# Indirect DMAs moved beside TensorE's work, paced by its products, with one looped expert body

## The chip, the cores and the metric

One core of one Trainium2 chip runs the whole program in one launch. The metric is the device time in microseconds (us) from the launch to the end of the output transfer. The engines are TensorE (PE; its weight loads are listed as PEld), VectorE (DVE), ScalarE (ACT), GpSimd (POOL) and SyncE (SP). TensorE's clock has two levels, 1.2 and 2.4 GHz; the profile gives the granted clock as a share of the higher one.

## The reference

3125 nodes with 256 features pass through four layers, each added to the layer's input after a layer norm:

1. An attention layer over 53,125 edges: an edge's score is the sum of a projection of its source node and one of its 128 edge attributes; softmax over the edges of a destination; a weighted sum of source rows.
2. Eight experts (256 to 512, GELU, back to 256); each node adds up the two that its gate picks.
3. A graph convolution over the same edges with given weights, then a batch norm.
4. Four experts, of which each node takes two, weighted by a softmax over scores that come from a small four-head graph attention over 32,768 other edges and one loop for each node.

```python
h = gelu(einsum('td,edh->teh', xf, W1) + b1)          # layer 2, all experts
y = einsum('teh,ehd->ted', h, W2) + b2
out = einsum('ted,te->td', y, mask)                   # layer 4: gate from the attention
```

## The kernel before

The nodes are padded to 25 tiles (`NT`) of 128, and `S.x` holds all of them in SBUF, 256 floats per tile and partition. Tiles are worked on in `OUT` = 5 groups of `U` = 5. Edges come in 416 chunks (`NC`) of 128. Each engine has a queue of its own instructions per block, with semaphores between them; blocks follow one another, and a stage ends in a barrier. So the order of work is that in which the functions are called: setup and first projection; sorting of the other edges' records (`emit_sort_edges`); **edge scores** (`emit_edge_scores`); first aggregation (a0); ranking of edges (se); projection and top two (l1); **first experts** (`emit_experts`, f0); projection (l2), second aggregation (a1), batch norm; projection (l3); **routing** (`emit_routing`); **second experts** (`emit_experts`, f1); output.

*Scatters.* The sort and the ranking give each edge a place in a list in DRAM. Writing the records there takes indirect DMAs of GpSimd, 128 records each: 704 in all, in three `Scatter`s. `sa` (176) runs beside the edge scores: ScalarE copies a record and its place into one of eight slots (L922), and GpSimd issues from the slot (L938). `sb` (112) and `sc` (416) run beside the first experts: GpSimd copies into a slot itself (L949), waits for its copy, and issues (L953). Eight semaphores (`put`) tell when a slot's DMA has landed. Nothing else holds the scatters back.

*Edge scores.* 16 pieces of 26 chunks. Per piece TensorE does 26 products with the edge attributes (L382) and, per chunk, three products of a one-hot matrix with the source scores in three bf16 parts (L387); VectorE picks and adds (L352 to L362).

*Experts.* TensorE's loop has two experts in its body, ten turns, and runs four times (f0) or two (f1). A turn is a group of five tiles: four up products of 2 x 320 columns over two halves of the features (L767), then the down products of the turn before (L752), five tiles of four products each. ScalarE applies GELU to 640 columns at a time (L783). VectorE first adds gate times second bias for all tiles and experts (L792, one add for each of 25 tiles and each expert), and then gate times each down product (L800). Weights have two sets of buffers that SyncE fills in turn.

*Routing.* GpSimd gathers 281 times 128 rows (L1339, 16 semaphores in turn) into `land`. VectorE waits for them all, then does the attention as scans along a partition, with three carries across partitions by way of TensorE; the scans' state is a contiguous tile `state` (L1413 to L1431). SyncE stores the result, 25 more gathers fetch each node's sums (L1346), and normalization, top two and softmax give `gate1`. The second experts come after that, since each add is gated. At the end two transfers write `S.x` out (L1697, L1698).

Of the kernel before, what the change touches and what calls it, by code (L numbers as in the profile page):

```python
# [1 line left out]

# [7 lines left out]
ALU = mybir.AluOpType  # L10
# [3 lines left out]
P = 128  # L14
N = 3125
# [27 lines left out]
GRING = 16  # L43
SELF = 1 << 14
# [251 lines left out]
def emit_edge_scores(nc, S, A, scatter):  # L296
# [4 lines left out]
    split, hot, mm, used, read = sem("es_split"), sem("es_hot"), sem("es_mm"), sem("es_used"), sem("es_read")  # L301
    HALF = PIECE // 2
    with ExitStack() as ctx:
# [23 lines left out]
        @block.gpsimd  # L327
        def _(pool):
            scatter.run_copied(pool)

        @block.scalar
        def _(act):
            scatter.copy_records(act)
# [41 lines left out]
        def _(pe):  # L375
            pe.wait_ge(split, 1)
            with pe.Fori(0, NPIECE // 2) as o:
                for i in range(2):
                    pe.wait_ge(read, 2 * o + i + 1)
                    pe.wait_ge(arrived[i], 32 * o + 32)  # L380
                    for c in range(PIECE):
                        nc.tensor.matmul(ps[i][:, 2, c:c + 1], ea[:, i, c * P:(c + 1) * P], S.we_attn[:, 0:1],  # L382
                                         start=True, stop=True)
# [6 lines left out]
                    ins.then_inc(mm, 1)  # L390
# [308 lines left out]
def emit_experts(nc, S, tag, A, n_experts, gate, beside=()):  # L699
# [3 lines left out]
    STEPS, HALF = 2 * OUT, U * P // 2  # L703
    arrived = [sem(f"{tag}_w{i}") for i in range(2)]
    up_done, hid_ready, down_done, added, b2_in = (sem(f"{tag}_{n}") for n in ("up", "hid", "down", "add", "b2"))
    W1, b1, W2, b2 = A[tag + "_W1"], A[tag + "_b1"], A[tag + "_W2"], A[tag + "_b2"]
    with ExitStack() as ctx:
        sb = lambda n, s, d: ctx.enter_context(nc.sbuf_tensor(tag + n, s, d))
        w1 = [sb(f"w1_{i}", [P, KD, H0], F32) for i in range(2)]
        w2 = [sb(f"w2_{i}", [P, KH, D], F32) for i in range(2)]  # L710
        bias1 = [sb(f"b1_{i}", [P, KH], F32) for i in range(2)]
        hid = [sb(f"hid{i}", [P, KH, 2, HALF], F32) for i in range(2)]
        b2_rows = sb("b2", [P, n_experts, D], F32)
        up = [ctx.enter_context(nc.psum_tensor(f"{tag}up{i}", [P, 2, 512], F32)) for i in range(2)]
        down = [ctx.enter_context(nc.psum_tensor(f"{tag}dn{i}", [P, 512], F32)) for i in range(4)]
        block = ctx.enter_context(nc.Block())

        @block.sync
        def _(sp):
            def load(e, i):  # L720
                sp.dma_start(w1[i][:], W1[bass.ds(e, 1), :, :].rearrange("a (k p) h -> p (a k) h", p=P)).then_inc(arrived[i], 16)  # L721
                sp.dma_start(w2[i][:], W2[bass.ds(e, 1), :, :].rearrange("a (k p) d -> p (a k) d", p=P)).then_inc(arrived[i], 16)  # L722
                with nc.allow_non_contiguous_dma(reason="biases, one element to a partition"):
                    sp.dma_start(bias1[i][:], b1[bass.ds(e, 1), :].rearrange("a (k p) -> p (a k)", p=P)).then_inc(arrived[i], 16)  # L724

            load(0, 0)
            sp.dma_start(b2_rows[:], b2.unsqueeze(0).to_broadcast([P, n_experts, D])).then_inc(b2_in, 16)
            load(1, 1)
            with sp.Fori(0, n_experts // 2 - 1) as o:
                for i in range(2):  # L730
                    sp.wait_ge(down_done, 1 + o * (STEPS * U) + (i + 1) * (OUT * U))
                    load(o * 2 + 2 + i, i)
            for scatter in beside:
                scatter.finish(sp)

        if beside:
            @block.gpsimd
            def _(pool):
                for scatter in beside:
                    scatter.run(pool)  # L740

        @block.tensor
        def _(pe):
            pe.sem_inc(down_done, 1)
            with pe.Fori(0, n_experts // 2) as o:
                def down_step(s):
                    pe.wait_ge(hid_ready, 1 + o * (STEPS * KH) + (s + 1) * KH)
                    for j in range(U):
                        r = s * U + j
                        pe.wait_ge(added, 1 + o * (STEPS * U) + max(r - 3, 0))  # L750
                        for k in range(KH):
                            ins = nc.tensor.matmul(down[r % 4][:, 0:D],  # L752
                                                   hid[s % 2][:, k, :, :].rearrange("p a n -> p (a n)")[:, j * P:(j + 1) * P],
                                                   w2[s // OUT][:, k, :], start=(k == 0), stop=(k == KH - 1))
                        ins.then_inc(down_done, 1)

                for s in range(STEPS):
                    e, grp = s // OUT, s % OUT
                    if grp == 0:
                        pe.wait_ge(arrived[e], o * 48 + 48)  # L760
                    for m in range(KH):
                        q = s * KH + m
                        pe.wait_ge(hid_ready, 1 + o * (STEPS * KH) + max(q - 1, 0))
                        for k in range(KD):
                            for a in range(2):
                                col = grp * U * P + a * HALF
                                ins = nc.tensor.matmul(up[q % 2][:, a, 0:HALF], w1[e][:, k, m * P:(m + 1) * P],  # L767
                                                       S.xnT[:, k, col:col + HALF], start=(k == 0), stop=(k == KD - 1))
                        ins.then_inc(up_done, 1)
                    if s >= 1:  # L770
                        down_step(s - 1)
# [967 lines left out]
```

## Time and profile before

| what | us |
|---|---|
| median of 3 runs (4732.02 to 4745.17) | 4738.67 |
| the profiled execution, its own time | 4740.56 |
| its span in the trace | 4738.8 |
| TensorE busy | 2597.9 (55%) |
| GpSimd busy | 2052.5 (43%) |
| VectorE busy | 1511.6 (32%) |
| ScalarE busy | 719.7 (15%) |

The mean granted clock is 0.67. Busy shares are averages over stages with different limits, so they are read stage by stage: by windows of the span, by the timeline, and by what each engine waited for. "issue" as a releaser is time in which an engine waited for nothing that the profile shows.

### The profile page before, as it was taken

The page shows a single profiled execution, that of the slowest core. Times are in us where ns is not written, and L with a number is a line of the kernel's source. Part 1 is how long each engine was busy: PE and PEld are TensorE (multiplying, and loading weights), DVE is VectorE, ACT ScalarE, POOL GpSimd, SP SyncE. Part 2 cuts the span into 40 slices and gives each one's busy share as a digit, 9 for nine tenths or more (in the row PEclk, how much of TensorE's full clock was granted, in tenths as well). Part 3 has the DMA queues.
Part 4 walks back from the last instruction along what each step waited for, and adds up shares of the span by engine and source line. Part 5 has one row for each costly group of instructions (what it writes and reads, how often), then busy time and mean ns, then how long its engine had stood idle before and what let it go on. Part 6 is the DMA issues. An engine that isn't in the chain of part 4 may idle for free. (4 is left out here: it accounts for less than half of the span.)

```text
span 4738.8 us, 46888 instructions
## 1 busy us (share of the span) xinstructions
PE 2597.9 (55%) x10550; PEld 1805.6 (38%) x10551; DVE 1511.6 (32%) x3656; ACT 719.7 (15%) x2517; POOL 2052.5 (43%) x2454
## 2 busy tenths in 40 slices
PE   3194268565555515599999100577777520002898
PEld 3052258233323204377777100433333320001676
DVE  5941012656665485511111000322222320035211
ACT  0163100222222202011111000111111110000111
POOL 0004620456665502755565655266666147741000
PEclk8555555567676656799999555665666655556999
DMA  2021124222222300010000000233333101101000
GB/s 71 10 70 58 44 108 155 64 74 77 79 80 74 80 0 27 1 18 10 10 20 1 1 1 8 62 89 89 89 91 88 25 8 10 9 5 54 9 9 27
DMA packets 125166, 213.75 MB, mean 45 GB/s; under 512 B 56225, under 2 KB 83190, under 8 KB 122806
## 3 DMA queue, kind: packets, MB, share of 16 engines
q0 software_dynamic: 75808, 125.28, 10.9%
q1 hardware_dynamic: 49302, 87.79, 5.5%
q8 instruction: 27, 0.44, 0.0%
q14 instruction: 29, 0.24, 0.0%
HBM read 197.42 MB, written 15.52 MB: 45 GB/s over the span
## 5 line engine op out<-in xcount | busy, mean ns | idle before, releaser
L496 POOL DMA_INDIRECT a0rows<-table,a0idx x462 | 474.8, 1028 | 521.8 <-ACT a0idx L481 408.8
L496 POOL DMA_INDIRECT a1rows<-table,a1idx x444 | 421.8, 950 | 323.8 <-ACT a1idx L481 179.5
L953 POOL DMA_INDIRECT erecords<-sc_slot x416 | 408.5, 982 | 330.2 <-POOL sc_slot L949 314.6
L526 PE MATMUL a1ps<-a1rows,a1w 128*128 128x256 f32 x888 | 435.7, 616 | 181.9 <-DMA a1rows<-table,a1idx 123.5
L526 PE MATMUL a0ps<-a0rows,a0w 128*128 128x257 f32 x924 | 409.6, 577 | 185.3 <-DMA a0rows<-table,a0idx 97.1
L752 PE MATMUL f0dn<-f0w,f0hid 128*128 128x256 f32 x1600 | 353.3, 380 | 60.4 <-DVE k_x L800 60.4
L1339 POOL DMA_INDIRECT gt_land<-table_gat,gt_source x281 | 279.6, 995 | 227.4 <-DVEq L1368 142.1
L526 PEld LDWEIGHTS a1ps<-a1rows,a1w 128*128 128x128 f32 x888 | 215.5, 284 | 402.1 <-issue 287.2
L938 POOL DMA_INDIRECT records<-sa_slot x176 | 170.3, 968 | 445.8 <-ACT sa_slot L922 389.6
L526 PEld LDWEIGHTS a0ps<-a0rows,a0w 128*128 128x128 f32 x924 | 221.6, 273 | 371.4 <-issue 199.6
L767 PE MATMUL f0up<-k_xnT,f0w 128*128 128x320 f32 x1280 | 353.7, 435 | 15.1 <-DMA f0b<-in_f_b 15.1
L752 PEld LDWEIGHTS f0dn<-f0w,f0hid 128*128 128x128 f32 x1600 | 305.0, 191 | 106.3 <-DVE k_x L800 60.8
L767 PEld LDWEIGHTS f0up<-k_xnT,f0w 128*128 128x128 f32 x1280 | 245.2, 192 | 114.0 <-issue 17.3
L800 DVE SCALAR_TENSOR_TENSOR k_x<-f0dn,k_gate,k_x 128x256 f32<-128x256 f32 x200 | 96.5, 484 | 574.1 <-PE f0dn L752 552.6
L1503 PE MATMUL gt_psT<-k_ident,gt_tail 128*4 128x128 f32 (+1 forms) x3 | 1.1, 378 | 430.8 <-DVEq L1354 430.8
L565 DVE TENSOR_SCALAR a1w<-k_iota,k_elane,k_eweight 128x128 f32<-128x128 f32 x444 | 146.0, 367 | 280.4 <-PE a1ps L526 144.3
L767 PE MATMUL f1up<-k_xnT,f1w 128*128 128x320 f32 x640 | 178.1, 438 | 78.7 <-DMA f1b<-in_f_b 78.7
L783 ACT ACTIVATE f0hid<-f0up,f0b 128x640 f32<-128x640 f32 x160 | 127.3, 795 | 619.1 <-PE f0up L767 616.3
L125 PE MATMUL l2tp<-k_ident,l2xn 128*128 128x128 f32 x50 | 12.0, 426 | 368.0 <-DVE l2xn L91 368.0
L382 PE MATMUL es_ps<-k_we_attn,es_ea 128*128 128x1 f32 x832 | 179.3, 347 | 51.7 <-issue 38.7
L382 PEld LDWEIGHTS es_ps<-k_we_attn,es_ea 128*128 128x128 f32 x832 | 180.6, 331 | 49.8 <-issue 36.4
L953 POOL DMA_INDIRECT records<-sb_slot x112 | 160.9, 1437 | 85.0 <-POOL sb_slot L949 81.9
(382 smaller groups left out, 3609.2 us busy)
## 6 DMA issues: line engine op xcount, KB each, us to landing
es_ea<-in_eaT SPq DMA_DIRECT2D x16, 1664.0 KB
es_lane<-lane_row SPq DMA_DIRECT2D x16, 832.0 KB
so_rowl<-glane_row SPq DMA_DIRECT2D x32, 256.0 KB
f0w<-in_f_W SPq DMA_DIRECT2D x16, 512.0 KB
a0rows<-table,a0idx POOLq DMA_INDIRECT x462
a1rows<-table,a1idx POOLq DMA_INDIRECT x444
erecords<-sc_slot POOLq DMA_INDIRECT x416
table<-k_tbl SPq DMA_DIRECT2D x10, 650.0 KB, 3.6
```

The lines of the kernel that those rows point to most:

```text
L125: ins = nc.tensor.transpose(tp[:, i % SLOTS, k * P:(k + 1) * P], xn[:, i, k * P:(k + 1) * P], S.ident[:])
L382: nc.tensor.matmul(ps[i][:, 2, c:c + 1], ea[:, i, c * P:(c + 1) * P], S.we_attn[:, 0:1], start=True, stop=True)
L496: pool.indirect_dma_start(rows[:, i, 0:TW], None, table, bass.IndirectOffsetOnAxis(ap=idx[:, i:i + 1], axis=0)).then_inc(gathered[i], 16)
L526: nc.tensor.matmul(sum_of(t), w[:, i, :], rows[:, i, 0:width], start=False, stop=False).then_inc(agg_done, 1)
L565: nc.vector.tensor_scalar(w[:, i, :], S.iota[:, 0:P], S.elane[:, bass.ds(c + i, 1)], S.eweight[:, bass.ds(c + i, 1)], ALU.is_equal, ALU.mu ...
L752: ins = nc.tensor.matmul(down[r % 4][:, 0:D], hid[s % 2][:, k, :, :].rearrange("p a n -> p (a n)")[:, j * P:(j + 1) * P], w2[s // OUT][:, ...
L767: ins = nc.tensor.matmul(up[q % 2][:, a, 0:HALF], w1[e][:, k, m * P:(m + 1) * P], S.xnT[:, k, col:col + HALF], start=(k == 0), stop=(k == ...
L783: nc.scalar.activation(hid[s % 2][:, m, :, :], up[m % 2][:, :, 0:HALF], ACT.Gelu, bias=bias1[s // OUT][:, m:m + 1]).then_inc(hid_ready, 1)
L800: nc.vector.scalar_tensor_tensor(S.x[:, t * D:(t + 1) * D], down[r % 4][:, 0:D], gate[:, t, bass.ds(o * 2 + s // OUT, 1)], S.x[:, t * D:(t ...
L938: pool.indirect_dma_start(self.rec_dram, bass.IndirectOffsetOnAxis(ap=self.slot[:, i, 0:1], axis=0), self.slot[:, i, 1:self.rec.shape[2]], ...
L953: pool.indirect_dma_start(self.rec_dram, bass.IndirectOffsetOnAxis(ap=slot[:, i, 0:1], axis=0), slot[:, i, 1:R + 1], None).then_inc(self.p ...
L1339: pool.indirect_dma_start(land[:, j, :], None, S.table_gat, bass.IndirectOffsetOnAxis(ap=source[:, j:j + 1], axis=0)).then_inc(gathered[la ...
```

## The change

1. *Scatters* read the sorted records in place: no slots, no copies by ScalarE or GpSimd. GpSimd's code is unrolled, each with a wait for its lane (eight) and a wait `pace` for TensorE's progress.
2. *Edge scores:* TensorE increments `step` 51 times a piece; scatter n of 176 waits until TensorE is no more than one piece behind its share.
3. *First experts:* one expert body and in it one turn, looped over experts and groups. A turn's up products come in halves of 3 and 2 tiles, then its own five down tiles. One set of weights is live; the next is loaded beside it and copied over, W1 by VectorE, W2 by ScalarE. The bias adds are made five at a time ahead of each turn's gated adds. Scatter n of 528 waits until TensorE is no more than `AHEAD` = 6 tiles behind its share of the 200.
4. *Last stage:* routing and second experts are one block. The experts run first, ungated, with results plus bias kept in SBUF (`y`, and `xnT` for the last); the 281 gathers run beside them, gather n paced in the same way against 100 tiles. Then follow the attention, now in place in `land` with strides, the 25 gathers, the gate, and 100 gated adds, with a transfer out after each group.
5. SBUF only: tiles of the edges are given back before the last stage, and attention tiles share an arena with the experts' weights.

```diff
 # edge scores
+            def pace(pool):
+                steps = next(issued) * NPIECE * STEPS // (scatter.last - scatter.first)
+                if steps > STEPS:
+                    pool.wait_ge(step, steps - STEPS)
+            scatter.run(pool, pace)
-            scatter.copy_records(act)
...
                         nc.tensor.matmul(ps[i][:, 2, c:c + 1], ea[:, i, c * P:(c + 1) * P], S.we_attn[:, 0:1],
-                                         start=True, stop=True)
+                                         start=True, stop=True).then_inc(step, 1)
...
-                    ins.then_inc(mm, 1)
+                        ins.then_inc(step if c < PIECE - 1 else mm, 1)
 # Scatter
+    def run(self, pool, pace):
+        R = self.rec.shape[2]
+        for c in range(self.first, self.last):
+            turn, lane = divmod(c - self.first, 8)
+            if turn:
+                pool.wait_ge(self.put[lane], 16 * turn)
+            pace(pool)
+            pool.indirect_dma_start(self.rec_dram, bass.IndirectOffsetOnAxis(ap=self.rec[:, c + 1, 0:1], axis=0),
+                                    self.rec[:, c + 1, 1:R], None).then_inc(self.put[lane], 16)
 # first experts
+                def pace(pool):
+                    tiles = next(issued) * n_experts * NT // total
+                    if tiles > AHEAD:
+                        pool.wait_ge(down_done, U + tiles - AHEAD)
...
+            with nc.Fori(0, n_experts, engines=[pe.engine], head_slot={pe.engine: 0}) as e:
+                with pe.Fori(0, OUT) as g:
+                    turn = e * OUT + g
+                    pe.wait_ge(live1, e + 1)
+                    for half, (a, b) in enumerate(HALVES):
+                        size = (b - a) * P
+                        for m in range(KH):
+                            q = half * KH + m
+                            pe.wait_ge(hid_ready, turn * PER + q + 1)
+                            for k in range(KD):
+                                ins = nc.tensor.matmul(up[q % 2][:, 0:size], w1[:, k, m * P:(m + 1) * P],
+                                                       S.xnT[:, k, bass.ds(g * (U * P) + a * P, size)],
+                                                       start=(k == 0), stop=(k == KD - 1))
+                            ins.then_inc(up_done, 1)
+                    pe.wait_ge(live2, e + 1)
...
+                        for j in range(a, b):
+                            pe.wait_ge(added, turn * U + j + 1)
+                            for k in range(KH):
+                                ins = nc.tensor.matmul(down[j][:, 0:D], hid[half][:, k, (j - a) * P:(j - a + 1) * P],
+                                                       w2[:, k, :], start=(k == 0), stop=(k == KH - 1))
+                            ins.then_inc(down_done, 1)
...
+        def add_tiles(v, e, g):
+            for j in range(U):
+                nc.vector.scalar_tensor_tensor(x_of(j), b2_rows[:, bass.ds(e, 1), :].rearrange("p a d -> p (a d)"), gate_of(j),
+                                               x_of(j), ALU.mult, ALU.add)
+            v.drain()
+            for j in range(U):
+                v.wait_ge(down_done, U + (e * OUT + g) * U + j + 1)
+                nc.vector.scalar_tensor_tensor(x_of(j), down[j][:, 0:D], gate_of(j), x_of(j), ALU.mult, ALU.add).then_inc(added, 1)
+            v.drain()
...
+            def weights_over(e):
+                v.wait_ge(up_done, e * (OUT * PER))
+                v.wait_ge(arrived1, e * 16 + 16)
+                nc.vector.tensor_copy(w1[:], next1[:]).then_inc(live1, 1)
 # last stage
+                tiles = j * NE1 * NT // J
+                if tiles > AHEAD:
+                    pool.wait_ge(down_done, U + tiles - AHEAD)
                 pool.indirect_dma_start(land[:, j, :], None, S.table_gat,
                                         bass.IndirectOffsetOnAxis(ap=source[:, j:j + 1], axis=0)).then_inc(gathered[lane], 16)
...
+                    nc.vector.tensor_tensor(y[:, bass.ds(e * (NT * D) + g * (U * D) + j * D, D)], down[j][:, 0:D],
+                                            b2_rows[:, bass.ds(e, 1), :].rearrange("p a d -> p (a d)"), ALU.add).then_inc(taken, 1)
...
-                nc.vector.tensor_tensor_scan(state[:, f, :], decay[:, h, :], state[:, f, :], 0.0, ALU.mult, ALU.add)
+                nc.vector.tensor_tensor_scan(land[:, :, f], decay[:, h, :], land[:, :, f], 0.0, ALU.mult, ALU.add)
...
+            for g in range(OUT):
+                for e in range(NE1):
+                    for t in range(g * U, (g + 1) * U):
+                        x_of = halves(S.x[:, t * D:(t + 1) * D])
+                        y_of = last_y(t) if e == NE1 - 1 else halves(y[:, (e * NT + t) * D:(e * NT + t + 1) * D])
+                        nc.vector.scalar_tensor_tensor(x_of, y_of, S.gate1[:, t, e:e + 1], x_of, ALU.mult, ALU.add)
+                    v.drain()
+                v.sem_inc(tiled, 1)
```

## Rows read from the trace of the kernel before

**Rows 1.** The page's costliest groups: count; busy, mean ns; idle before, releaser
```profile
L953 POOL DMA_INDIRECT erecords<-sc_slot x416 | 408.5, 982 | 330.2 <-POOL sc_slot L949 314.6
...
L1339 POOL DMA_INDIRECT gt_land<-table_gat,gt_source x281 | 279.6, 995 | 227.4 <-DVEq L1368 142.1
...
L953 POOL DMA_INDIRECT records<-sb_slot x112 | 160.9, 1437 | 85.0 <-POOL sb_slot L949 81.9
```

**Rows 2.** Chain that ended last, in time: start us, us, what
```profile
4412.42 8.63 PE f1dn L752 x40
...
4550.42 17.23 PE f1up L767 x64
```

**Rows 3.** Windows, edge scores: us, TensorE busy (count), granted clock, DMA share, GB/s
```profile
403.00:642.00 239.00, 53.50 (x364) 0.50 0.10 31
...
440.00:480.00 40.00, 5.32 (x32) 0.50 0.02 1
...
650.00:690.00 40.00, 40.00 (x393) 0.50 0.51 195
```

**Rows 4.** The same window, GpSimd
```profile
440.00:480.00 40.00, 26.30 (x28) 0.50 0.02 1
```

**Rows 5.** Timeline, edge scores: start us, us, what, count [idle before]
```profile
402.88 11.26 PE L382 MATMUL es_ps<-k_we_attn,es_ea 128*128 128x1 f32 x52 [12.82 <-DMA es_lane<-lane_row]
...
429.11 0.18 PE L387 MATMUL es_ps<-es_parts,es_hot 128*128 128x25 bf16 x1 [2.63 <-issue]
...
569.59 0.96 POOL L938 DMA_INDIRECT records<-sa_slot  x1 [0.30 <-ACT sa_slot L922]
...
575.67 0.56 PE L387 MATMUL es_ps<-es_parts,es_hot 128*128 128x25 bf16 x15 [0.54 <-issue]
...
576.39 0.96 POOL L938 DMA_INDIRECT records<-sa_slot  x1 [3.30 <-issue]
...
824.34 0.99 POOL L496 DMA_INDIRECT a0rows<-table,a0idx  x1 [181.93 <-ACT a0idx L481]
```

**Rows 6.** Windows, first and second experts: each engine's busy us (count), clock
```profile
2080.00:2200.00 120.00, 120.00 (x503) 95.22 (x502) 16.65 (x35) 22.27 (x28) 68.00 (x117) 1.00 0.07 10
...
4520.00:4640.00 120.00, 120.00 (x503) 95.11 (x502) 16.45 (x34) 22.24 (x28) 0.00 (x0) 1.00 0.03 9
```

**Rows 7.** Timeline of the first experts and what follows them
```profile
1860.00 1.04 POOL L953 DMA_INDIRECT records<-sb_slot  x1 [0.83 <-POOL sb_slot L949]
...
1867.05 19.51 PE L767 MATMUL f0up<-k_xnT,f0w 128*128 128x320 f32 x64 [15.08 <-DMA f0b<-in_f_b]
...
1869.58 9.99 DVE L792 SCALAR_TENSOR_TENSOR k_x<-f0b,k_gate,k_x 128x256 f32<-128x256 f32 x25 [11.10 <-DMA f0b<-in_f_b]
...
1872.05 8.36 POOL L953 DMA_INDIRECT records<-sb_slot  x1 [0.76 <-POOL sb_slot L949]
...
2102.62 0.97 POOL L953 DMA_INDIRECT records<-sb_slot  x1 [0.76 <-POOL sb_slot L949]
...
2964.57 0.14 DVE L1627 MEMSET k_tbl<- 128x100 f32 x1 [341.10 <-PEq L1525]
```

**Rows 8.** Timeline of the last stage
```profile
3843.14 0.95 POOL L1339 DMA_INDIRECT gt_land<-table_gat,gt_source  x1 [142.10 <-DVEq L1368]
...
4210.18 2.95 DVE L1379 TENSOR_TENSOR gt_best<-gt_land,gt_start 128x1124 f32<-128x1124 f32 x1 [365.14 <-issue]
...
4348.35 0.38 SPq L721 DMA_DIRECT2D f1w<-in_f_W  x1
...
4724.00 0.39 SPq L1697 DMA_DIRECT2D out_x<-k_x  x1
```

**Rows 9.** VectorE's groups by shape, last stage: count; busy, mean ns; idle before
```profile
L1431 DVE SCALAR_TENSOR_TENSOR gt_land<-gt_best,gt_init,gt_state 128x281 f32<-128x281 f32 x20 | 14.2, 930 | 0.1
...
L1420 DVE TENSOR_TENSOR_SCAN gt_state<-gt_decay,gt_state 128x281 f32<-128x281 f32 x20 | 12.8, 720 | 0.1
...
L792 DVE SCALAR_TENSOR_TENSOR k_x<-f1b,k_gate,k_x 128x256 f32<-128x256 f32 x100 | 39.9, 479 | 10.8 <-DMA f1b<-in_f_b 9.1 <-issue 1.7
```

More of the change, by code:

```diff
@@ L3 @@
+import itertools
+import math
 from contextlib import ExitStack
@@ L726, in _, with load @@
[L726 to L732, printed above, removed]
+            def load(e):
+                sp.dma_start(next1[:], W1[bass.ds(e, 1), :, :].rearrange("a (k p) h -> p (a k) h", p=P)).then_inc(arrived1, 16)
@@ L738, in _ @@
             def _(pool):
+                total = sum(scatter.last - scatter.first for scatter in beside)
+                issued = itertools.count()
+                def pace(pool):
+                    tiles = next(issued) * n_experts * NT // total
+                    if tiles > AHEAD:
+                        pool.wait_ge(down_done, U + tiles - AHEAD)
                 for scatter in beside:
-                    scatter.run(pool)
+                    scatter.run(pool, pace)
         @block.tensor
@@ L743, in _ @@
         def _(pe):
[L744 to L771, printed above, removed]
-                down_step(STEPS - 1)
@@ new lines, in _ @@
+            act.wait_ge(small, 32)
+            with act.Fori(0, n_experts) as e:
+                act.wait_ge(down_done, U + e * NT)
+                act.wait_ge(arrived2, e * 16 + 16)
+                nc.scalar.copy(w2[:], next2[:]).then_inc(live2, 1)
+                nc.scalar.copy(bias_now[:].unsqueeze(1), bias1[:, bass.ds(e, 1), :])
+                act.drain()
+                with act.Fori(0, OUT) as g:
+                    turn = e * OUT + g
+                    for half, (a, b) in enumerate(HALVES):
+                        act.wait_ge(down_done, turn * U + b)
+                        for m in range(KH):
+                            q = half * KH + m
+                            act.wait_ge(up_done, turn * PER + q + 1)
+                            nc.scalar.activation(hid[half][:, m, :], up[q % 2][:, 0:(b - a) * P], ACT.Gelu,
+                                                 bias=bias_now[:, m:m + 1]).then_inc(hid_ready, 1)
@@ L963, in finish @@
     def finish(self, sp):
         for i in range(8):
-            sp.wait_ge(self.put[i], 16 * (self.last - self.first))
+            sp.wait_ge(self.put[i], 16 * ((self.last - self.first) // 8))
         if self.rec_sb is not None:
@@ new lines, in _ @@
+            v.sem_inc(taken, U)
+            v.wait_ge(arrived1, 16)
+            nc.vector.tensor_copy(w1, next1).then_inc(live1, 1)
+            v.wait_ge(small, 32)
+            with v.Fori(0, NE1 - 1) as e:
+                with v.Fori(0, OUT - 1) as g:
+                    take_tiles(e, g)
+                weights_over(e + 1)
+                with v.Fori(OUT - 1, OUT) as g:
+                    take_tiles(e, g)
+            for g in range(OUT):
+                for j in range(U):
+                    v.wait_ge(down_done, U + ((NE1 - 1) * OUT + g) * U + j + 1)
+                    nc.vector.tensor_tensor(last_y(g * U + j), halves(down[j][:, 0:D]), halves(b2_rows[:, NE1 - 1, :]),
+                                            ALU.add).then_inc(taken, 1)
```

353 lines of the change are left out of this document (201 added, 152 removed).

## Prediction, made before the changed kernel ran

> **What bounds the kernel now.** I read the page's list of costliest groups first: GpSimd's indirect DMAs lead it in three stages [rows 1]. The chain that ended last reaches back only through the last stage, the second experts, which is TensorE end to end: 8.63 us for a group's down products, 17.23 us for two groups' up products, so 17.24 us for a turn of five tiles [rows 2]. The other stages have to be read in windows and timelines, each by which engine ends last.
>
> *Edge scores.* From 440 to 480 us TensorE is busy 5.32 us with 32 products; from 650 to 690 us, when no scatter is left, it is busy all 40 us with 393 [rows 3]. Both stretches have the granted clock at 0.50, the 1.2 GHz level, so the clock is not the difference. GpSimd is busy 26.30 of the same slow 40 us [rows 4]. In the timeline the first 52 products run at once (11.26 us, beside scatters); later ones come one at a time, 2.6 us apart, waiting for nothing that the profile shows ("issue"). A scatter takes 0.96 us and follows the one before by 0.30 us. Where GpSimd paused for 3.30 us, 15 products ran in 0.56 us before it resumed. The next stage's first gather is at 824.34 [rows 5]. So a dense run of indirect DMAs nearly stops TensorE here.
>
> *First experts.* TensorE did 503 products in 120 us at clock 1.00 beside scatters, and 503 in 120 us in the second experts, without any [rows 6]. There a scatter cycle is 1.92 us: 0.97, a copy of the record, and 0.76 of waiting for that copy. So scatters with such gaps cost TensorE nothing. GpSimd finishes last: the next stage's VectorE waits 341.10 us and starts at 2964.57. At the start, 25 bias adds of VectorE fill 9.99 us, and one scatter inside them takes 8.36 us [rows 7].
>
> *Last stage.* The first gather is at 3843.14, VectorE takes the gathered rows up at 4210.18 after 365.14 us of waiting, the second experts start only at 4348.35, and the output leaves at 4724.00 [rows 8].
>
> **The change, part by part.**
>
> *First experts.* TensorE has 40 turns of 17.24 us = 690 us [rows 2]; column counts of the products stay (384 and 256 instead of 320 and 320), and at two PSUM buffers ScalarE's shorter activations lie beside the next products. It starts at about 1870, where it started at 1867.05 [rows 7]: the first weight copy is new on VectorE. An add over 256 columns took 479 ns [rows 9], so I bound a copy of 1024 by nothing and 4 x 0.48 = 1.9 us. Of its eight copies, and ScalarE's eight, all but the first lie beside products (a group's downs, 8.6 us, or its ups); uncovered they would cost 16 x 1.9 = 30 us. I take 8 us in all, and TensorE ends near 2568. The loop now turns 40 times, not 4; the old edge-score loop turns about every 26 us and TensorE is still busy 40.00 of 40.00 us [rows 3], so I cost a turn's branch at nothing.
>
> GpSimd loses the copies and their wait. 528 scatters x (0.98 + 0.30) = 676 us, with the duration of [rows 1] and the gap of [rows 5]. It is then slowed by the bias adds, which move from one block of 200 to five per turn, and still number 200. Before, the 112 scatters that met them averaged 1437 ns [rows 1] where a free one is 967 ns [rows 7]: 112 x 0.47 = 53 us. The floor is nothing (the adds fall where GpSimd waits for its pace), the ceiling 200 x 0.48 = 96. I take 53. The added lane and pace waits come out of constants; 281 unrolled gathers, also with lane waits, show the same spacing (365 / 281 = 1.30 us) [rows 8]. The pace lets GpSimd run six tiles, some 16 scatters, ahead, and demands 13.2 scatters a turn: 13.2 x 1.28 = 16.9 us of 17.24. So GpSimd is nearly always on the verge of being last, and the pace costs little. From 1860 it ends at 1860 + 676 + 53 = 2589, and with landing and reading back, some 12 us, the stage at about 2600: **365 us saved**. If TensorE alone bound it, 2580.
>
> The bias adds are where the Trainium skill speaks against the change. "SBUF — State Buffer", section "Who interferes with whom", has VectorE and GpSimd share a port pair as an exclusive lock, which a VectorE operation with two SBUF inputs takes against a GpSimd operation that reads SBUF. By an exclusive lock, an estimate from that page, all 96 us would be added and the sum would be 43 us longer; the measured 53 us decides, as the adds and scatters are the same.
>
> *Second experts beside the gathers.* 281 gathers at 1.30 us still end near 4210; the pace demands 14.05 a turn, 18.3 us, more than TensorE's 17.24, so TensorE does not hold them back. TensorE: start near 3850, 20 x 17.24 = 345 us, some 6 us of low clock at the start: 4201. The bias adds ahead of the products go: VectorE adds the bias as it takes a result from PSUM, one SBUF input each. After the gathers the attention took 4348.35 - 4210.18 = 138 us [rows 8]. Its 20 scans now run in place with strides: between no change and the difference of a strided to a contiguous pass, 930 against 720 ns [rows 9], 4 us; the wide product before them may lose as much. I take 146 us. Then 100 gating adds at 0.48 us, 48 us, and 20 drains: 52. Output goes out by groups, so only the last group's transfer lies open: between 3 us and the 14.8 us that the whole took (4738.8 - 4724.0); I take 6. End: 4212 + 146 + 52 + 6 = 4416: **323 us saved**.
>
> *Edge scores.* Floor: 16 pieces x 130 products at 393 in 40 us = 212 us from 402.88, or 176 x 1.27 = 223 from 394, so 617, and 7 us of VectorE: 624, 200 us saved. Ceiling: each scatter costs TensorE what it costs now: nothing saved. Pacing GpSimd to one piece ahead makes it pause whenever TensorE falls behind, and a pause frees TensorE [rows 5]; but 11 scatters a piece take 14 us of a piece's 13.2, so dense runs stay. I take the middle, **100 us**. The 1248 added increments of TensorE ride on products.
>
> Sum: 4738.8 - 365 - 323 - 100 = 3951 of span; 1.8 us lie around it, and the profiled execution (4740.56) is 1.9 above the median of the runs. Forecast: **3953 us**.
>
> **The rivals.**
>
> *Edge scores gain nothing* (or all). If a scatter costs TensorE the same however it is paced: 4053. For it: 14 us of scatters per 13.2 us of products leaves hardly a gap. If the pace cures it wholly: 3853.
>
> *TensorE is slowed by dense scatters in the experts too, in part.* The cycle falls from the 1.92 us that was harmless to 1.28, which in the edge scores was not. If a product must find its place in GpSimd's gaps, 8.0 products a scatter cycle (503 x 1.92 / 120) went through 0.95 us of gaps; after, 5.5 a scatter (40 turns of 72, by 528) need 0.64 us, not 0.30: 528 x 0.34 = 180 us more, and for the gathers 5.1 each, 0.30 x 281 = 85 us more: 4218. Against it: the first 52 products of the edge scores ran beside dense scatters, and one turn's body (72 products) is looped where before ten turns lay in a row.
> That last point is where "Runtime: NRT & Kernel Launch", section "Instruction fetch mechanics", bears: it has an engine hold a small window of instructions and fetch a page when a branch leaves it. No row here shows a fetch; by that rule a short body would be spared, this rival would fall away, and the sum would stand.
>
> *Slower.* If TensorE stands still beside every scatter as it did in the edge scores: it did 364 products from 403 to 642 [rows 3] where 2348 fit at 393 in 40 us, 15.5%. Then the first experts take 676 + 690 - 0.155 x 676 = 1261 us against 1104 now: +157; the second experts with gathers 365 + 345 - 57 = 653, and with the same tail of 204 us the end at 4700: -39; the edge scores nothing. 4859. It turns into a loss once an issue costs TensorE about 0.85 us (688 us over 809 issues); here it would be 1.1.
>
> *A turn's branch costs* a wait of 2.6 us, like those of [rows 5]: 40 x 2.6 = 104 in the first experts, less the 20 us by which GpSimd is later, and 20 x 2.6 = 52 in the second, less 9: 127 us, 4080. Against it the busy edge-score loop [rows 3].
>
> **How the numbers follow.** Forecast as summed, with the edge scores saving 40 to 160 us and the experts within 40 us: 0.50, own range 3860 to 4030. Edge scores nothing: 0.14; all: 0.10. Partial slowing: 0.15, to 4260. Branches: 0.05. Slower: 0.06. The range, 3845 to 4270, leaves out the last and tails of the others. Faster by over 0.3% (some 14 us, about what a measurement of this kernel can tell from no change): 0.93; within: 0.01; slower: 0.06.
>
> **What would show it.** Right: in the first experts 503 products per 120 us beside a scatter cycle near 1.3 us; no stretch of GpSimd alone at its end; bias adds with scatters of over 2 us beside them; the second experts' last product before the last gather; 50 us of gating adds at the end. In the edge scores, products waiting for "issue" only in short stretches. Wrong: "issue" waits of TensorE in the experts, a turn well over 17.24 us, a clock under 1.00 there, or GpSimd waiting long for the pace.

## The result and the profile after

The changed kernel takes 4387.47 us (median of 8 runs, 4376.77 to 4401.36) against 4733.16 us before on the same chip: a ratio of 0.9274, 95% interval 0.9256 to 0.9292. It is faster by 7.3%, 346 us, where 786 were forecast (3953 us against the 4738.67 then known), and the time lies above the forecast range of 3845 to 4270 us.

| stage, us of the span | before | after | saved | forecast |
|---|---|---|---|---|
| edge scores (first scatter to the next stage's first gather) | 430.4 | 286.2 | 144 | 100 |
| first experts (first scatter to the next stage) | 1104.6 | 1049.4 | 55 | 365 |
| last stage (first gather to the end) | 895.7 | 739.4 | 156 | 323 |

The rows of these stages in the changed kernel, against [rows 5, 7, 8]: first the gathers of the stage behind the edge scores (the first starts at 679.1; the edge scores' first scatter is at 392.9), then starts in time.

```profile
L503 POOL DMA_INDIRECT a0rows<-table,a0idx x462: 943/949/1733, 679.1 to 1493.4; - x154
```
```profile
1714.93 1.01 POOL L958 DMA_INDIRECT records<-k_recg  x1 [207.87 <-POOLq L864]
...
2764.36 0.14 DVE L1757 MEMSET k_tbl<- 128x100 f32 x1 [1.46 <-PEq L1653]
...
3639.63 0.95 POOL L1389 DMA_INDIRECT gt_land<-table_gat,gt_source  x1 [142.34 <-DVEq L1418]
...
4191.00 2.96 DVE L1457 TENSOR_TENSOR gt_arena<-gt_land,gt_arena 128x1124 f32<-128x1124 f32 x1
...
4328.82 6.35 DVE L1570 SCALAR_TENSOR_TENSOR k_x<-gt_y,k_gate,k_x 128x256 f32<-128x256 f32 x15
...
4372.22 0.41 SPq L1376 DMA_DIRECT2D out_x<-k_x  x1
```

The page's groups, against [rows 1], and what GpSimd, TensorE and ScalarE waited for in the first experts (us in all, times, longest):

```profile
L958 POOL DMA_INDIRECT erecords<-k_rece x416 | 407.4, 979 | 419.2 <-PE f0dn L796 311.4
...
L1389 POOL DMA_INDIRECT gt_land<-table_gat,gt_source x281 | 266.2, 947 | 410.6 <-PE f1dn L1626 191.5
...
L786 PE MATMUL f0up<-k_xnT,f0w 128*128 x1280 | 491.6, 539 | 221.1 <-issue 117.9
```
```profile
POOL erecords L958 <- PE f0dn L796: 311.4, 62, 12.0
...
PE f0up L786 <- issue: 117.9, 54, 3.7
...
PE f0up L786 <- ACT f0hid L818: 90.9, 67, 3.8
...
ACT f0hid L818 <- DMA records<-k_recg: 146.4, 58, 5.1
```

GpSimd is no longer late by its own work: it waits 311.4 us for down products. TensorE's up products wait 117.9 us for "issue", which [rows 6] did not have, and 90.9 us for ScalarE's activations (`f0hid`, the GELU). ScalarE in turn stands for 146.4 us that the profile puts down to scatters, which no activation waits for. Windows of the two stages, TensorE alone from 403 to 642 us against [rows 3], then all engines from 2080 to 2200 us against [rows 6]:

```profile
403.00:642.00 239.00, 197.04 (x1824) 0.50 0.41 147
```
```profile
2080.00:2200.00 120.00, 92.17 (x317) 65.46 (x315) 21.60 (x48) 19.78 (x37) 61.29 (x63) 0.87 0.04 10
```

In the edge scores 1824 products stand where 364 stood. In the first experts it is the other way: 317 products in 120 us where there were 503, so a turn of 72 takes 27 us here (26 on average over the stage), not 17.24; the granted clock is 0.87 on average, where it was 1.00. The timeline shows one such turn:

```profile
2099.45 9.14 PE L796 MATMUL f0dn<-f0w,f0hid 128*128 128x256 f32 x40
...
2102.45 0.96 POOL L958 DMA_INDIRECT erecords<-k_rece  x1 [10.62 <-PE f0dn L796]
...
2108.43 2.74 PE L786 MATMUL f0up<-k_xnT,f0w 128*128 x8
...
2110.40 2.07 DVE L730 SCALAR_TENSOR_TENSOR k_x<-f0b,k_gate,k_x  x5 [1.02 <-issue]
...
2111.31 1.20 POOL L958 DMA_INDIRECT erecords<-k_rece  x1 [0.30 <-issue]
...
2113.91 0.58 ACT L818 ACTIVATE f0hid<-f0up,f0b1now 128x384 f32<-128x384 f32 x1 [3.80 <-issue]
...
2114.54 2.93 PE L786 MATMUL f0up<-k_xnT,f0w 128*128 x4 [3.37 <-issue]
...
2117.88 0.96 POOL L958 DMA_INDIRECT erecords<-k_rece  x1 [0.30 <-issue]
...
2120.22 6.88 PE L786 MATMUL f0up<-k_xnT,f0w 128*128 x20 [2.75 <-issue]
...
2126.94 8.80 PE L796 MATMUL f0dn<-f0w,f0hid 128*128 128x256 f32 x40
...
2129.59 0.96 POOL L958 DMA_INDIRECT erecords<-k_rece  x1 [10.76 <-PE f0dn L796]
```

A turn's five down tiles release 13 scatters, which GpSimd issues 0.30 us apart. The products go on beside the first of them (40 downs and 8 ups). Then ScalarE stands for 3.80 us ahead of an activation whose products are done: that is the delay that nothing in the program explains. TensorE stands for 3.37 us and resumes 0.05 us after that activation ends. Though the row says "issue", its next up products wait there: they go to the PSUM buffer that the activation empties, one of two. The same happens once more, up to 2120.22 us; the last scatter ends at 2118.8. The granted clock is 0.50 by now (windows of 2114.54 to 2117.50 and 2120.22 to 2122.90 us), so the first products after the stop run slowly; from 2126.94 us on it is 1.00. GpSimd stands for 10.76 us until the next down tile.

What this costs over the whole stage shows in two windows: the 2880 products as changed, and the same products with the DMAs out of the way (the first experiment below).

```profile
1719.70:2762.40 1042.70, 833.87 (x2880) 601.61 (x2880) 183.25 (x406) 175.89 (x336) 513.73 (x525) 0.86 0.04 10
```
```profile
2372.70:3068.90 696.20, 696.14 (x2880) 542.97 (x2880) 181.17 (x401) 177.14 (x336) 0.00 (x0) 1.00 0.04 11
```

Of the 347 us lost, TensorE stands for 209, and its products take 138 us longer (833.87 against 696.14), at a mean granted clock of 0.86 instead of 1.00. Counted over the trace, each of TensorE's 121 stands there ends within 0.14 us of the end of an activation; so do those in the second experts, 127 us in all. So what the dense DMAs hold up in the changed kernel's experts is ScalarE; TensorE waits for it, and then runs at a lower clock.

### The profile page after: what moved, and what is told of

Read it like the earlier page. It is cut to its first block and busy times, and to the rows that moved or that the text cites. A ratio compares the mean times of both kernels' runs of the same rounds, so it can differ in the third digit from the quotient of the medians.

```text
span 4379.0 us, 46881 instructions
## 1 busy us (share of the span) xinstructions
PE 2795.2 (64%) x10550; PEld 1871.2 (43%) x10551; DVE 1521.7 (35%) x3668; ACT 759.2 (17%) x2605; POOL 1888.4 (43%) x1926
## 5 line engine op out<-in xcount | busy, mean ns | idle before, releaser
L786 PE MATMUL f0up<-k_xnT,f0w 128*128 x1280 | 491.6, 539 | 221.1 <-issue 117.9
L958 POOL DMA_INDIRECT records<-k_recg x288 | 287.8, 999 | 760.6 <-ACTq L306 366.6
L958 POOL DMA_INDIRECT erecords<-k_rece x416 | 407.4, 979 | 419.2 <-PE f0dn L796 311.4
L786 PEld LDWEIGHTS f0up<-k_xnT,f0w 128*128 128x128 f32 x1280 | 293.2, 240 | 409.2 <-issue 203.2
L735 DVE SCALAR_TENSOR_TENSOR k_x<-f0dn,k_gate,k_x 128x256 f32 (+1 forms) x200 | 96.6, 484 | 712.1 <-PE f0dn L796 638.6
L1616 PE MATMUL f1up<-k_xnT,gt_arena 128*128 x640 | 242.5, 533 | 139.6 <-issue 99.3
L818 ACT ACTIVATE f0hid<-f0up,f0b1now 128x384 f32<-128x384 f32 (+1 forms) x320 | 166.8, 527 | 793.3 <-PE f0up L786 603.6
L1616 PEld LDWEIGHTS f1up<-k_xnT,gt_arena 128*128 128x128 f32 x640 | 143.8, 235 | 233.5 <-issue 148.1
L703 ACT ACTIVATE a0w<-a0nb,k_score 128x128 f32 x462 | 144.4, 391 | 244.6 <-DVE a0nb L640 205.1
L488 ACT COPY a1idx<-k_esource 128x1 int32 x444 | 83.0, 192 | 584.6 <-PE a1ps L533 415.4
```

What stands on the lines that cost most here:

```text
L703: nc.scalar.activation(w[:, i, :], nb[:, bass.ds(g % RING, 1), i, :].rearrange("p a n -> p (a n)"), ACT.Exp, bias=S.score[:, bass.ds(c + i ...
L786: ins = nc.tensor.matmul(up[q % 2][:, 0:size], w1[:, k, m * P:(m + 1) * P], S.xnT[:, k, bass.ds(g * (U * P) + a * P, size)], start=(k == 0 ...
L818: nc.scalar.activation(hid[half][:, m, :], up[q % 2][:, 0:(b - a) * P], ACT.Gelu, bias=bias_now[:, m:m + 1]).then_inc(hid_ready, 1)
L958: pool.indirect_dma_start(self.rec_dram, bass.IndirectOffsetOnAxis(ap=self.rec[:, c + 1, 0:1], axis=0), self.rec[:, c + 1, 1:R], None).the ...
L1616: ins = nc.tensor.matmul(up[q % 2][:, 0:size], w1[:, k, m * P:(m + 1) * P], S.xnT[:, k, bass.ds(g * (U * P) + a * P, size)], start=(k == 0 ...
```

## The experiments

All are edits of the changed kernel unless said. "Products" is the time of the first experts from the first up product to the last downs, 1043 us as changed. Experiments without a range were run once, on chips on which the kernel before took 4706 to 4740 us.

**TensorE apart from the DMAs.** Edit: `+ pe.wait_ge(scatter.put[i], ...)` for all scatters ahead of the first experts, the same for `gathered` ahead of the second; no pace.

> The changed kernel, but TensorE starts the first experts only when all 528 scatters have landed, and the second experts only when all 281 gathers have; neither is paced. Theory D (a dense run of indirect DMAs, 0.30 us apart, slows what TensorE and ScalarE issue beside it): alone, the looped turn takes 17.24 us and not the 26 us of the changed kernel. First experts 676 + about 700 us, the last stage 165 us longer than now, the whole about 4875 us. Theory B (the looped body costs 26 us a turn by itself, at each branch back): 676 + 1040 us in the first experts, the whole about 5390 us.

4871.17 us; products 696 us; a window of TensorE alone:

```profile
2400.00:2520.00 120.00, 120.00 (x501) 93.81 (x500) 32.01 (x71) 29.90 (x57) 0.00 (x0) 1.00 0.03 9
```

501 products in 120 us: the looped turn costs 17.25 us, and the copies of weights and the branches next to nothing (696 us for 40 turns of 17.24, 690). Theory B falls.

**No pace.** Edit: `- pool.wait_ge(down_done, U + tiles - AHEAD)`, in both stages.

> The changed kernel without the pace in the first experts and the last stage (the edge scores stay paced). If the pace is what keeps TensorE moving (in a run without end it does 15% of its work), the first experts take about 1260 us, gathers and second experts 655, the whole 4690 us. If an indirect DMA costs TensorE the same however it is paced, the time stays at 4380 us, with all of TensorE's loss while GpSimd is busy and turns of 17.24 us after that.

4825.33 us, products 1357 us. The window, and lines of the timeline:

```profile
2080.00:2200.00 120.00, 25.48 (x56) 15.24 (x56) 1.45 (x3) 1.90 (x4) 89.56 (x88) 0.54 0.02 1
```
```profile
1904.77 0.47 ACT L817 ACTIVATE f0hid<-f0up,f0b1now 128x256 f32<-128x256 f32 x1 [10.73 <-DMA records<-k_recg]
...
1915.96 0.47 ACT L817 ACTIVATE f0hid<-f0up,f0b1now 128x256 f32<-128x256 f32 x1 [10.72 <-DMA records<-k_recg]
...
1916.57 3.78 PE L795 MATMUL f0dn<-f0w,f0hid 128*128 128x256 f32 x8 [13.34 <-issue]
...
1925.75 0.59 PE L795 MATMUL f0dn<-f0w,f0hid 128*128 128x256 f32 x1 [2.41 <-issue]
...
1927.15 0.29 PEld L795 LDWEIGHTS f0dn<-f0w,f0hid 128*128 128x128 f32 x1 [2.51 <-issue]
...
1928.55 0.59 PE L795 MATMUL f0dn<-f0w,f0hid 128*128 128x256 f32 x1 [2.21 <-issue]
```

Beside dense scatters TensorE does 56 products where 501 fit, 11%, and ScalarE stands for 10.7 us ahead of a single activation (the releaser that the row names is a scatter, which no activation waits for). The 13.34 us ahead of the down products at 1916.57 are a wait for the activation just before them. The last three rows are TensorE's own delay: weight loads and products of one tile, with no semaphore between them, start one by one, 1.4 us apart. Over the stage, 476 of TensorE's 598 us of standing end right behind an activation, and 122 are its own. Without the pace, laying scatters beside products gains only 46 us against the run with the work apart. The pace is worth some 440 us.

**No pace in the edge scores.** Edit: `scatter.run(pool, lambda pool: None)`.

> The changed kernel with its edge scores unpaced, all else as changed. If the pace is what shortened the edge scores (286 us now, 430 before), they go back to 420 us or more and the whole to about 4520 us. Rival: the shortening came from dropping ScalarE's copies and their semaphores; then the whole stays at 4380 us.

4520.06 us, as the pace's theory had it; the edge scores take 444 us. From 440 to 480 us, TensorE:

```profile
440.00:480.00 40.00, 2.64 (x15) 0.50 0.02 0
```

**Straight code.** Edit: `for g in range(OUT)` in place of `Fori(0, OUT)` on TensorE and ScalarE.

> The changed kernel with the five turns of an expert written out in the loops of TensorE and ScalarE (a branch per expert, not per turn; constant addresses within an expert). Theory B, or a slow supply of instructions after each branch back while DMAs are dense: turns near 17.24 us but for one in five, the first experts near 740 us, the whole 3950 to 4050 us. Theory D without regard to branches: still about 26 us a turn, 4380 us; slower if straight code suffers more, as it did in the edge scores of before.

4330.69 us, but the products of the first experts take 1040 us, against 1043 as changed. It is not the branch back. Here too all of TensorE's standing, 214 us, ends right behind activations, so it is ScalarE that comes late with straight code as well. Of the 50 us by which this profiled execution is shorter than that of the changed kernel, 19 lie in the second experts' products (524 us against 543) and 19 ahead of the first experts' first scatter, where the edit changes nothing; why is not known.

```profile
2080.00:2200.00 120.00, 97.57 (x347) 72.59 (x345) 23.07 (x51) 19.45 (x37) 58.87 (x61) 0.87 0.05 10
```

**A small copy between DMAs.** GpSimd copies a few numbers that nobody reads, and waits for that copy, ahead of each indirect DMA. Edit, in both stages, with the pace kept (shown for the scatters; the gathers have the same):

```diff
+ nc.gpsimd.tensor_copy(gap[:], rec[:, c + 1, 0:2]).then_inc(gapped, 1)
+ pool.wait_ge(gapped, c - first + 1)
  pool.indirect_dma_start(...)
```

> The changed kernel with a small copy on GpSimd, and a wait for it, ahead of each scatter of the first experts and each gather of the last stage, so that they come about 1.9 us apart as before, still paced. Theory D: turns of 17.24 us again beside them (500 products in 120 us), TensorE done after about 700 us, GpSimd last at 528 x 1.92 = 1014 us in the first experts and 281 x 1.9 = 534 us in the last stage; the whole about 4320 us. Theory B: turns stay at 26 us, the whole 4380 us or more.

3985.05 us, far below both expectations. The copy did not bring back the old cycle of 1.92 us, but one of 1.44:

```profile
2101.06 0.19 POOL L960 COPY k_gap<-k_rece 128x2 int32<-128x2 int32 x1
...
2101.53 0.96 POOL L962 DMA_INDIRECT erecords<-k_rece  x1 [0.28 <-POOL k_gap L960]
...
2102.50 0.19 POOL L960 COPY k_gap<-k_rece 128x2 int32<-128x2 int32 x1
```

Products take 777 us. So 0.18 us more between DMAs (0.48 for 0.30) gives back most of what the products lost.

**The same without the pace.**

> The kernel with the small copy ahead of each indirect DMA (cycle 1.44 us, 3985 us in all) without the pace in the first experts and the last stage. If the spacing alone is what keeps TensorE moving, the time stays within 20 us of 3985 us and turns stay near 18.5 us. If the pace is still needed, well above 4100 us (without it and without spacing it was 4825 us).

3985.57 us, products 734 us: with the spacing the pace has nothing left to do. The same kernel again, for its time:

> The kernel with the small waited-for copy ahead of each indirect DMA of the first experts and the last stage, no pace there, and the edge scores paced as changed, timed: 3975 to 3995 us, 0 to 15 us below the one that is spaced in the edge scores too, whose edge scores took 299 us against 285.

3984.06 us (3974.98 to 3999.36), a ratio to before of 0.8456 (0.8437 to 0.8475). It beats the changed kernel by 9%, and with the next run it is the fastest here. Its products take 719 us: two executions of one kernel differ by 15 us in this stage. Its window:

```profile
2080.00:2200.00 120.00, 115.33 (x474) 88.50 (x472) 30.66 (x69) 29.64 (x56) 95.63 (x164) 1.00 0.05 10
```

**Spaced in the edge scores too, no pace anywhere.**

> The changed kernel with no pace anywhere, and the small waited-for copy ahead of each indirect DMA in the edge scores, the first experts and the last stage (cycle 1.44 us). If spacing alone does what the pace was for in the edge scores too, these take 176 x 1.44 = 253 us and some 15 more, against 286 paced, and the whole is 3960 to 3990 us. If the edge scores need the pace, they go towards 430 us and the whole above 4050 us.

3990.01 us, ratio 0.8465 (0.8442 to 0.8488): equal within the interval. The edge scores take 299 us, more than the 268 expected and than the 285 with the pace.

**The copy without a wait.** Edit: the first of these copies (paced), without `then_inc` and `wait_ge`.

> The spaced kernel with a one-column copy ahead of each indirect DMA that nothing waits for, so that the spacing is between 1.27 and 1.44 us, perhaps 1.35. If the loss grows evenly with density, about half of it comes back: 4150 to 4200 us. If there is a threshold near 1.27 us (what the DMAs take), turns are near 18 us and the whole is 3940 to 3990 us, below the spaced kernel, since GpSimd ends its DMAs earlier.

4089.16 us, products 857 us; 0.35 us between DMAs, and 415 products in 120 us:

```profile
2104.40 0.19 POOL L960 COPY k_gap<-k_rece 128x1 int32<-128x1 int32 x1
...
2104.75 0.98 POOL L961 DMA_INDIRECT erecords<-k_rece  x1 [0.16 <-issue]
...
2105.73 0.20 POOL L960 COPY k_gap<-k_rece 128x1 int32<-128x1 int32 x1
```
```profile
2080.00:2200.00 120.00, 107.13 (x415) 80.13 (x414) 24.41 (x54) 25.09 (x48) 89.86 (x151) 0.96 0.05 10
```

Paced, the products thus take 1043 us at 0.30 us between DMAs, 857 at 0.35 and 777 at 0.48: the loss is steep there, neither even nor at one point.

**Copies put together.** Eight of them, then eight DMAs at 0.30 us:

> The spaced kernel with its small copies put together: eight of them, each waited for, ahead of every eight indirect DMAs, which then follow one another at 0.30 us. The mean spacing stays at 1.44 us. If a mean rate or a backlog over some ten DMAs decides, 3980 to 4020 us, with turns near 18.5 us. If the pause after each single DMA decides, turns go back towards 26 us and the whole to 4300 us or more.

3992.97 us (paced), products 744 us, 467 in 120 us, with one DMA in 1.51 us on average:

```profile
2080.00:2200.00 120.00, 115.85 (x467) 88.38 (x465) 30.95 (x70) 29.49 (x56) 91.92 (x156) 0.99 0.06 14
```

Six copies for eight DMAs, nothing paced:

> As the kernel without pace and spaced everywhere, but with six small copies ahead of every eight DMAs, which follow one another at 0.30 us: mean cycle about 1.44 us. If the mean rate decides, the same time within 25 us, 3940 to 3990 us. If the pause after each DMA decides, the edge scores, where the first dense runs stopped TensorE, lose most, and the whole is above 4050 us.

4212.25 us, ratio 0.8941 (0.8921 to 0.8962), products 855 us:

```profile
2080.00:2200.00 120.00, 108.83 (x434) 81.63 (x435) 29.56 (x67) 28.02 (x54) 90.64 (x141) 0.99 0.07 15
```

One DMA in 1.45 us on average, against 1.48 with even spacing (unpaced too), whose products take 725 us: nearly the same rate, 130 us apart. But the eight copies do not lose by being together: at 1.51 us, and with a pace for which GpSimd waited only some 10 us, the products take 744 us, where even and paced they took 777; in the second experts it is 365 us against 425. So pooling by itself is not the cause; between 1.45 and 1.51 us a small step in the pause costs much, and no run tells the length of a pause from the mean rate. With the edge scores paced instead:

> The same with the edge scores paced and dense as in the changed kernel: if six copies by eight do as well as the pace there, within 20 us of the one before; otherwise the difference of the two is what pace or spacing is worth in the edge scores.

4162.35 us, ratio 0.8823 (0.8791 to 0.8856); the edge scores take 285 us against 340, and the products 860.

**Half the rows.** Edit: `rec[0:64, ...]` in the 416 scatters of the second list, which leaves out the other half of its records; no pace in the first experts.

> The changed kernel without pace in the first experts, and with only 64 of the 128 rows written by each of the 416 scatters of the second list (the other records are left out, so the second aggregation adds up only half of its edges). If what starves TensorE is the number of rows that the DMAs move in a time (128 in 1.27 us starve it, 128 in 1.44 us do not), 64 in about 1.2 us leave it alone: turns near 17.3 us beside these scatters, the first experts about 760 us, the whole about 4090 us. If it is the number of indirect DMAs, TensorE stays nearly stopped beside them, as in the unpaced kernel (38 products in 100 us), and the whole is near 4650 us.

4685.35 us, products 1357 us as with all rows (the gathers of the last stage keep their pace here):

```profile
2080.00:2200.00 120.00, 27.44 (x60) 16.23 (x60) 1.45 (x3) 2.48 (x5) 92.51 (x87) 0.53 0.01 1
```

So it is not the number of rows moved that slows TensorE and ScalarE: as many DMAs with half the rows slow them as much.

**Register additions in the pause.** Four, and twelve, ahead of each DMA:

> The changed kernel, unpaced in the first experts and the last stage, with four register additions of GpSimd ahead of each indirect DMA there in place of the small copy: no work on data between the DMAs. If these widen the gap between DMAs beyond 0.30 us and the gap is what matters, TensorE runs in proportion (a gap of 0.35 us with a copy gave 857 us for the first experts' products, 0.48 us gave 734). If they vanish beside the DMA's own 0.30 us, 4825 us as unpaced.

> The same with twelve register additions. If the gap by itself frees TensorE, and it is now 0.45 us or more, the first experts' products take about 740 us and the whole about 4000 us, as with the waited-for copy. If it takes an instruction on data between two DMAs, TensorE stays nearly stopped beside them and the whole is near 4800 us.

4825.2 and 4830.19 us. They did not widen the pause (0.30 us), so they do not decide whether a pause or an instruction on data is needed; with twelve:

```profile
2080.00:2200.00 120.00, 23.02 (x52) 13.81 (x52) 1.94 (x4) 1.42 (x3) 89.45 (x87) 0.54 0.02 1
```

**A pure pause.** Edit: `pool.wait_ge(put of the DMA before)`, for each DMA, then for every second one; no pace, no copy.

> The changed kernel, unpaced in the first experts and the last stage, where each indirect DMA there waits until the one before it has landed (about 2.2 us after its start): no copies, a pure pause. If the pause alone frees TensorE, its products run at 500 in 120 us beside DMAs some 2.4 us apart, are done after about 700 us, and GpSimd is last: 528 x 2.4 = 1270 us in the first experts, the whole near 4730 us. If an instruction on data between the DMAs is what frees it, TensorE stays slowed beside them.

5284.0 us: a DMA takes 2.86 us to land and be followed, more than the 2.4 expected, so GpSimd is later still. But beside it TensorE runs in full; window, then two scatters:

```profile
2080.00:2200.00 120.00, 120.00 (x500) 94.02 (x500) 32.01 (x71) 30.06 (x57) 28.24 (x30) 1.00 0.04 11
```
```profile
2203.92 0.96 POOL L960 DMA_INDIRECT erecords<-k_rece  x1 [1.89 <-DMA erecords<-k_rece]
...
2206.79 0.96 POOL L960 DMA_INDIRECT erecords<-k_rece  x1 [1.91 <-DMA erecords<-k_rece]
```

> The same, but only every second DMA waits for the landing of the one before: pairs at 0.30 us, then a pause, some 1.8 us apart on average. If a pause is needed after each DMA, TensorE is slowed (turns over 20 us); if one after every second does, turns are near 17.3 us, the first experts take about 960 us and the whole is near 4250 us.

4564.29 us (2.1 us a DMA, not 1.8), products 702 us, TensorE in full:

```profile
2080.00:2200.00 120.00, 120.00 (x500) 93.73 (x499) 32.10 (x71) 29.89 (x57) 56.08 (x58) 1.00 0.04 10
```
```profile
2083.15 0.96 POOL L960 DMA_INDIRECT erecords<-k_rece  x1 [0.30 <-issue]
...
2086.00 0.96 POOL L960 DMA_INDIRECT erecords<-k_rece  x1 [1.89 <-DMA erecords<-k_rece]
```

The pause frees TensorE without any instruction on data in it, and one after every second DMA is enough if it is 1.9 us. The mean rate falls with it, so these two runs do not separate the two either.

## Why the prediction was wrong

**The step that failed** is in the first experts' part: "TensorE has 40 turns of 17.24 us", with GpSimd "nearly always on the verge of being last, and the pace costs little". The turn is 17.25 us with the DMAs away (501 products in 120 us), and 26 us on average beside them: the term of 690 us measured 1043. What the runs showed in its place: dense scatters hold up ScalarE, TensorE stands for 209 us behind late activations, and its products take 138 us longer at a granted clock of 0.86. GpSimd waited 311.4 us for the pace. All four signs of being wrong that the forecast had named are there. The forecast had read in [rows 3 to 5] that a dense run of indirect DMAs nearly stops TensorE, and in [rows 6, 7] that one with pauses of 0.95 us does not; the change takes those pauses away, and the forecast still took the harmless end. 310 us of the forecast saving went there; the same step beside the gathers cost 167: gathers and products took 551 us, from 3639.63 to 4191.00, not 367. The edge scores gave 44 more than forecast, so the sum missed by less than its failed step.

**Why the paced rival fell short too.** It priced the slowing by the gap that a product needs and came to 4218. Measured, TensorE does 11% of its work beside a dense run without end, and most of its standing is a wait for ScalarE, which no rival had. Paced, the two then take turns: 13 scatters in 16.7 us, some 9 us for TensorE, 26 us a turn. The slower rival's price, 4859, lies near the unpaced run (4825), in part by luck: there the first experts take 1364 us, not 1261, and the edge scores give back 146 that the rival put at nothing. Its share of 15% was close to the 11% measured, but it left out that the first products beside a burst run freely.

**The bias adds** were priced at 53 us. One scatter beside the five adds of a turn took 1.20 us instead of 0.96, about 0.24 x 40 = 10 us. The exclusive lock of the Trainium skill's "SBUF — State Buffer", section "Who interferes with whom", would by the forecast's estimate hold the scatters for the whole of the adds, 2.07 us a turn; the measurement is far below it.

**The instruction window.** By the Trainium skill's "Runtime: NRT & Kernel Launch", section "Instruction fetch mechanics", a short looped body would have been spared. It was not, and code five times as long lost the same (1043 and 1040 us). Nor do transfers of code fill the time, as far as the trace records them: of the DMA queues that it names for instructions, the unpaced run has four packets from 1701 to 2408 us, while TensorE and ScalarE nearly stood, of at most 0.55 us each.

**Edge scores** were forecast at half of what can be had, 100; they saved 144, and the pace is what did it (444 us without). Why it does better there than in the experts was not tried; 51 increments a piece release scatters more evenly than five tiles a turn, and no product there waits for ScalarE.

**What held.** The attention after the gathers took 137.8 us (146 forecast), the gating adds with their drains 43.4 (52), the last transfers 6.8 (6). The scans with strides cost 854 ns against 720, and the last pass 920 against 930 [rows 9]:

```profile
L1509 DVE SCALAR_TENSOR_TENSOR gt_land<-gt_arena,gt_init,gt_land 128x281 f32<-128x281 f32 x20 | 16.6, 920 | 0.1
...
L1498 DVE TENSOR_TENSOR_SCAN gt_land<-gt_arena,gt_land 128x281 f32<-128x281 f32 x20 | 15.4, 854 | 0.1
```

The costs of the new expert body (copies of weights, branches, a group's products not overlapped with the next) do lie beside the products: 696 us for 690.

**Two slips of the forecast that carry nothing.** The added increments of the edge scores are 16 x 51 = 816, not 1248. Their products one at a time are 2.6 us apart at the row shown in [rows 5], but 1.25 on average in the slow window of [rows 3] (32 in 40 us).

## What to carry to other kernels

Before laying indirect DMAs of GpSimd beside TensorE's work, look at the pause between them, not at how much they move or how busy GpSimd is: here 0.30 us nearly stopped TensorE and ScalarE, 0.48 us took 5% of TensorE's speed, and 0.95 us nothing. Ask also which engine is late: in the changed kernel's experts TensorE's stops were waits for ScalarE, even where the row says "issue". If a copy between DMAs is removed because it seems idle work, check what its time did for the others; here a copy that nobody reads is worth some 400 us. In the experts a pace that ties bursts to products is the second-best cure: it gives back turns, not overlap; in the edge scores it did as well as the copy (285 against 299 us).

## What the runs showed of the hardware

- A dense run of indirect DMAs delays the next instructions of ScalarE and TensorE, with nothing to wait for: unpaced, TensorE's weight loads and products start 1.4 us apart where no activation is due, and ScalarE stands for 10.7 us ahead of an activation. In the paced turn shown it sets in after some DMAs (8 ups and 40 downs still ran beside the first), and TensorE resumes 1.4 us after the last one.
- The stops came with a lower clock: over the first experts' products the granted clock was 0.86, and the products took 834 us instead of 696 at 1.00.
- It goes by how closely the DMAs follow one another, not by their rows: 128 or 64 rows make no difference (56 and 60 products in 120 us). Whether the length of a pause or the mean rate decides, the runs do not tell: six copies put together ahead of eight DMAs lost 130 us against even spacing at nearly one rate (855 and 725 us), eight did not (744).
- Register additions of GpSimd, up to twelve, hide in the 0.30 us after a DMA.
- An unread copy of two numbers for each partition takes GpSimd 0.19 us, and waiting for it 0.28; that buys back 309 us of 347 in the first experts' products (1043 as changed, 734 spaced, 696 alone).

What lies behind the pause is open: which part the DMAs and the other engines' instructions share was not found. A change that takes ScalarE's activations out of TensorE's way was not tried.
